# Up factors in three loads, down factors by ScalarE's queue, down products in whole rounds

## The edit

The up factors come in three loads by SyncE's queue: the up-a factors with the first 256 columns of up-b for experts 0 to 3, the other 256 columns, and then experts 4 to 7 whole. The w1 products of the first round are made in two column halves. wi and the first two x rows are one load behind that, in one tensor. The down factors are one load of 640 KB that ScalarE issues once the first of the three has landed. The w2 products go in two whole rounds, chunk by chunk over the four row tiles, each round behind all four w1 copies of its banks, where before they were interleaved with single copies. The merge of row 0 is made in two column halves, and `up(0)` starts with the first. The warm-up has one matmul less. TensorE reads the ids later, and some waits that are implied by others are gone (on `out_made`, on `hidden_made` from row 16 on); for them `row_w1` waits for the relu instead of the up product from row 16 on.

```diff
-WARM_UP = (512,) * 6 + (256,)
+WARM_UP = (512,) * 5 + (256,)
 FIRST = 2
 EARLY = 16
+SLOT_SEEN = EARLY
 LOADED_AHEAD = 4
-PE_LOADED_AHEAD, PE_LOADED_FIRST = 12, 2
+PE_LOADED_AHEAD, PE_LOADED_FROM = 12, 2
...
-        xt_sb = sb("xt_sb", [128, B, S])
+        xt_rest = sb("xt_rest", [128, B - FIRST, S])
...
+        next_sb = sb("next_sb", [128, F + FIRST * S])
+        wi_sb, xt_first = next_sb[:, 0:F], next_sb[:, F:].rearrange("p (j t) -> p j t", j=FIRST)
+
+        def downf(r):
+            return downf_sb[:, r, :]
+
+        def xt(j):
+            return xt_first[:, j, :] if j < FIRST else xt_rest[:, j - FIRST, :]
...
-            for r in range(ROUNDS):
-                sp.dma_start(upf_sb[:, r, :], up_factors[r, :, :]).then_inc(upf_in[r], 16)
-            for r in range(ROUNDS):
-                sp.dma_start(downf_sb[:, r, :], down_factors[r, :, :]).then_inc(downf_in[r], 16)
-            sp.dma_start(wi_sb[:, :], wi_t).then_inc(wi_in, 16)
-            sp.dma_start(xt_sb[:, 0:FIRST, :], xt_0).then_inc(xt_in[0], 16)
+
+            sp.dma_start(upf_sb[:, 0, 0:D + HALF], up_0).then_inc(upf_in[0], 16)
+            sp.dma_start(upf_sb[:, 0, D + HALF:D + F], up_1).then_inc(upf_in[1], 16)
+            sp.dma_start(upf_sb[:, 1, :], up_2).then_inc(upf_in[2], 16)
+            sp.dma_start(next_sb[:, :], wi_and_rows).then_inc(next_in, 16)
             sp.dma_start(wo_sb[:, :, :], wo_t).then_inc(wo_in, 16)
-            sp.dma_start(xt_sb[:, FIRST:EARLY, :], xt_1).then_inc(xt_in[1], 16)
-            sp.dma_start(xt_sb[:, EARLY:B, :], xt_2).then_inc(xt_in[2], 16)
+            sp.dma_start(xt_rest[:, 0:EARLY - FIRST, :], xt_1).then_inc(xt_in[0], 16)
+            sp.dma_start(xt_rest[:, EARLY - FIRST:, :], xt_2).then_inc(xt_in[1], 16)
...
+            act.wait_ge(upf_in[0], 16)
+            act.dma_start(downf_sb[:, :, :], down_factors).then_inc(downf_in, 16)
+
             for e in (0, 2, 4, 6):
                 act.wait_ge(w1_product, e + 1)
-                act.activation(w1[:, e, :], table_bank(e)[:, :], ACT.Copy).then_inc(w1_by_act, 1)
-
-            act.wait_ge(w1_by_dve, 3)
-            act.activation(w1[:, 7, HALF:F], table_bank(7)[:, HALF:F], ACT.Copy).then_inc(w1_by_act, 1)
+                act.activation(w1[:, e, :], table_bank(e)[:, :], ACT.Copy).then_inc(w1_copied[e // TILES], 1)
+
+            act.wait_ge(half_copied, 1)
+            act.activation(w1[:, 7, HALF:F], table_bank(7)[:, HALF:F], ACT.Copy)\
+                .then_inc(w1_copied[1], 1)
 
             def copy_w2(e):
-                act.wait_ge(w2_product[e], 1)
+                act.wait_ge(w2_product[e // TILES], e % TILES + 1)
...
-            def copy_w1(e, columns=F):
+            def copy_w1(e, columns, copied):
                 dve.wait_ge(w1_product, e + 1)
-                dve.tensor_copy(w1[:, e, 0:columns], table_bank(e)[:, 0:columns]).then_inc(w1_by_dve, 1)
+                dve.tensor_copy(w1[:, e, 0:columns], table_bank(e)[:, 0:columns]).then_inc(copied, 1)
 
             def make_row_w1(j):
                 if j == FROM_PSUM:
                     dve.wait_ge(wi_copied, 1)
-                if j >= SLOTS:
-                    dve.wait_ge(up_product, j - SLOTS + 1)
-                dve.scalar_tensor_tensor(
-                    out=row_w1[:, j % SLOTS, :], in0=w1[:, bass.ds(experts[j], 1), :].rearrange("p e f -> p (e f)"),
-                    scalar=ALPHA, in1=wi_sb[:, :] if j < FROM_PSUM else wi_ps[:, :], op0=ALU.mult, op1=ALU.add).then_inc(row_w1_made, 1)
+
+                for cols in (slice(0, HALF), slice(HALF, F)) if j == 0 else (slice(0, F),):
+                    merge = dve.scalar_tensor_tensor(
+                        out=row_w1[:, j % SLOTS, cols],
+                        in0=w1[:, bass.ds(experts[j], 1), cols].rearrange("p e f -> p (e f)"), scalar=ALPHA,
+                        in1=wi_sb[:, cols] if j < FROM_PSUM else wi_ps[:, :], op0=ALU.mult, op1=ALU.add)
+
+                    if j == 0:
+                        merge.wait_op(w1_copied[1], TILES, "sem-ge")
+                    elif j >= SLOT_SEEN:
+
+                        merge.wait_op(hidden_made, j - SLOTS + 1, "sem-ge")
+                    elif j >= SLOTS:
+                        merge.wait_op(up_product, j - SLOTS + 1, "sem-ge")
+                    merge.then_inc(row_w1_made, 1)
...
-            copy_w1(1)
-            copy_w1(3)
-            copy_w1(7, HALF)
-            copy_w1(5)
-            dve.wait_ge(wi_in, 16)
-            dve.wait_ge(w1_by_dve, 4)
-            dve.wait_ge(w1_by_act, 5)
+            copy_w1(1, F, w1_copied[0])
+            copy_w1(3, F, w1_copied[0])
+            copy_w1(7, HALF, half_copied)
+            copy_w1(5, F, w1_copied[1])
+            dve.wait_ge(next_in, 16)
...
-            pe.wait_ge(ids_in, 16)
-            experts = [load_expert(j) for j in range(PE_LOADED_FIRST)]
-
-            for r in range(ROUNDS):
-                pe.wait_ge(upf_in[r], 16)
+            for load, r, begin, end in ((0, 0, 0, HALF), (1, 0, HALF, F), (2, 1, 0, F)):
+                pe.wait_ge(upf_in[load], 16)
                 for i in range(TILES):
                     tile = slice(i * TILE_ROWS, (i + 1) * TILE_ROWS)
-                    pe.matmul(table_bank(r * TILES + i)[:, :], upf_sb[tile, r, 0:D], upf_sb[tile, r, D:D + F],
-                              start=True, stop=True).then_inc(w1_product, 1)
-
-
-            def w2_products(*experts_and_chunks):
-                for e, c in experts_and_chunks:
-                    r, i = divmod(e, TILES)
-                    tile = slice(i * TILE_ROWS, (i + 1) * TILE_ROWS)
-                    product = pe.matmul(table_bank(e)[:, c * D:(c + 1) * D], downf_sb[tile, r, c * 128:(c + 1) * 128],
-                                        downf_sb[tile, r, F:F + D], start=True, stop=True)
-                    if c == CH - 1:
-                        product.then_inc(w2_product[e], 1)
+                    product = pe.matmul(table_bank(r * TILES + i)[:, begin:end], upf_sb[tile, r, 0:D],
+                                        upf_sb[tile, r, D + begin:D + end], start=True, stop=True)
+                    if end == F:
+                        product.then_inc(w1_product, 1)
+
+
+            def w2_products(r):
+                for c in range(CH):
+                    for i in range(TILES):
+                        tile = slice(i * TILE_ROWS, (i + 1) * TILE_ROWS)
+                        product = pe.matmul(table_bank(r * TILES + i)[:, c * D:(c + 1) * D],
+                                            downf(r)[tile, c * 128:(c + 1) * 128], downf(r)[tile, F:F + D],
+                                            start=True, stop=True)
+                        if c == CH - 1:
+                            product.then_inc(w2_product[r], 1)
 
             def up(j):
-                pe.wait_ge(row_w1_made, j + 1)
+
+                pe.wait_ge(row_w1_made, j + 2 if j else 1)
                 if j < SLOTS:
                     pe.wait_ge(w2_copied, COPIES_BEFORE_UP[j])
-                else:
+                elif j < SLOT_SEEN:
                     pe.wait_ge(hidden_made, j - SLOTS + 1)
                 for c in range(CH):
+                    if j == 0 and c == CH // 2:
+                        pe.wait_ge(row_w1_made, 2)
                     product = pe.matmul(up_ps[j % SLOTS][:, c * S:(c + 1) * S],
-                                        row_w1[:, j % SLOTS, c * 128:(c + 1) * 128], xt_sb[:, j, :],
+                                        row_w1[:, j % SLOTS, c * 128:(c + 1) * 128], xt(j),
                                         start=True, stop=True)
                 product.then_inc(up_product, 1)
 
-            def down(j, into):
-                pe.wait_ge(hidden_made, j + 1)
+
+            def down(j, into, hidden_seen):
+                if j + 1 > hidden_seen:
+                    pe.wait_ge(hidden_made, j + 1)
                 for c in range(CH):
                     product = pe.matmul(into, hidden[:, j, c, :],
                                         w2[:, bass.ds(experts[j], 1), c, :].rearrange("p e d -> p (e d)"),
@@ -258,47 +283,32 @@
                     experts.append(load_expert(j + PE_LOADED_AHEAD))
 
 
-
-            pe.wait_ge(downf_in[0], 16)
-            pe.wait_ge(w1_by_act, 1)
-            pe.wait_ge(w1_by_dve, 1)
-            w2_products((0, 0), (1, 0))
-            pe.wait_ge(w1_by_act, 2)
-            w2_products((0, 1), (1, 1), (2, 0))
-            pe.wait_ge(w1_by_dve, 2)
-            w2_products((0, 2), (1, 2), (2, 1), (3, 0))
-            w2_products((0, 3), (1, 3), (2, 2), (3, 1))
-            pe.wait_ge(downf_in[1], 16)
-            pe.wait_ge(w1_by_act, 3)
-            w2_products((4, 0), (2, 3), (3, 2))
-            pe.wait_ge(w1_by_act, 4)
-            w2_products((4, 1), (6, 0), (3, 3))
-            w2_products((4, 2), (6, 1))
-            pe.wait_ge(w1_by_dve, 4)
-            pe.wait_ge(w1_by_act, 5)
-            w2_products((4, 3), (6, 2), (5, 0), (7, 0))
```

(65 more changed lines are left out.)

## The program it belongs to

```python
hidden_i = jnp.einsum('bsd,fd->bsf', x, wi)
hidden_i += ALPHA * jnp.einsum('bsr,fr->bsf', jnp.einsum('bsd,rd->bsr', x, common_wi_a), common_wi_b)
hidden_i += _expert_lora(x, expert_ids, experts_wi_a, experts_wi_b)
hidden_i = jax.nn.relu(hidden_i)
hidden_o = jnp.einsum('bsf,df->bsd', hidden_i, wo)
hidden_o += ALPHA * jnp.einsum('bsr,dr->bsd', jnp.einsum('bsf,rf->bsr', hidden_i, common_wo_a), common_wo_b)
hidden_o += _expert_lora(hidden_i, expert_ids, experts_wo_a, experts_wo_b)
...
return hidden_o
```

## The kernel as it stood

| what | value |
|---|---|
| time, median of 3 (lowest to highest) | 71.63 us (71.06 to 71.86) |
| the profiled execution's own time | 71.29 us |
| its span in the trace | 69.3 us |
| TensorE matmul busy (PE) | 66.2 us, 95% |
| TensorE weight loads busy (PEld) | 62.0 us, 89% |
| VectorE busy (DVE) | 30.0 us, 43% |
| ScalarE busy (ACT) | 26.7 us, 39% |
| GpSimd busy (POOL) | 10.1 us, 15% |
| up products of rows (L245), 256 records | 31.3 us |
| down products of rows (L253), 248 records | 30.3 us |

### Profiler output for the unedited kernel

How to read it: one execution, slowest core, us unless ns; L and a number is a source line. 1 busy time by engine, 2 the same in 40 slices (tenths; PEclk the granted TensorE clock), 3 DMA queues, 4 the chain that set the end, 5 groups by cost and what they waited for, 6 DMA issues and landing times.

```text
span 69.3 us, 1784 instructions
## 1 busy us (share of the span) xinstructions
PE 66.2 (95%) x599; PEld 62.0 (89%) x599; DVE 30.0 (43%) x53; ACT 26.7 (39%) x47; POOL 10.1 (15%) x12
## 2 busy tenths in 40 slices
PE   5999999999999999999999999999999999999960
PEld 2243999999999999999999999999999999999950
DVE  0006898776877735054053252351450450520230
ACT  2406998888866650230330330320311302303300
POOL 1000007999990000000000000000000000000000
PEclk9999999999999999999999999999999999999999
DMA  0999999999100000220220201202202202202111
GB/s 0 284 304 341 428 434 421 430 425 383 43 0 0 0 9 0 76 76 0 82 74 5 76 24 52 80 5 76 76 0 76 80 5 76 77 4 76 56 57 38
DMA packets 4041, 8.23 MB, mean 119 GB/s; under 512 B 450, under 2 KB 2754, under 8 KB 3650
## 3 DMA queue, kind: packets, MB, share of 16 engines
q1 hardware_dynamic: 4032, 8.13, 31.5%
q10 hardware_dynamic: 2, 0.00, 0.0%
HBM read 6.03 MB, written 2.10 MB: 117 GB/s over the span
## 4 chain that ended last, share of the span: by engine, by line
PE 95%; DVE 0%; issue 0%
PE up_ps L245 41%; PE low_ps L253 40%; PE low_ps L213 4%; PE up_ps L225 3%; PE low_ps L233 2%; PE up_ps L233 2%; PE up_ps L253 2%; PE low_ps L225 1%; DVE out_sb L203 0%; PE wi_ps L233 0%; PE wi_ps L225 0%
## 5 line engine op out<-in xcount | busy, mean ns | idle before, releaser
L136 ACT ACTIVATE hidden<-up_ps 128x512 f32<-128x512 f32 x32 | 19.2, 599 | 34.4 <-PE up_ps L245 34.4
L245 PE MATMUL up_ps<-xt_sb,row_w 128*128 128x128 f32 x256 | 31.3, 275 | 0.0
L253 PE MATMUL low_ps<-w,hidden 128*128 x248 | 30.3, 275 | 0.0
L245 PEld LDWEIGHTS up_ps<-xt_sb,row_w 128*128 128x128 f32 x256 | 29.9, 192 | 0.1
L253 PEld LDWEIGHTS low_ps<-w,hidden 128*128 128x128 f32 x248 | 29.0, 192 | 0.0
L165 DVE SCALAR_TENSOR_TENSOR row_w<-w,wi_ps 128x512 f32<-128x512 f32 x29 | 19.8, 683 | 3.2 <-PE up_ps L245 2.9
L175 DVE TENSOR_TENSOR out_sb<-low_ps,x_sb 128x256 f32<-128x256 f32 x15 | 6.4, 425 | 25.8 <-PE low_ps L253 25.8
L116 POOL TENSOR_TENSOR w<-w_raw,wo_sb 128x512 f32<-128x512 f32 x8 | 9.9, 1284 | 10.3 <-ACT w_raw L132 10.3
L213 PE MATMUL low_ps<-const-bfloat16-1.0 128*128 128x512 bf16 (+1 forms) x7 | 2.9, 594 | 0.8 <-PEq L335 0.8
L158 DVE COPY w<-up_ps 128x512 f32<-128x512 f32 x1 | 0.7, 692 | 5.9 <-PE wi_ps L225 5.9
L213 PEld LDWEIGHTS low_ps<-const-bfloat16-1.0 128*128 128x128 bf16 x7 | 0.9, 135 | 2.1 <-issue 2.1
(11 more groups left out here) (20 smaller groups left out, 13.5 us busy)
## 6 DMA issues: line engine op xcount, KB each, us to landing
x_sb<-x SPq DMA_DIRECT2D x2, 1024.0 KB, 12.6
out<-out_sb SPq DMA_DIRECT2D x15, 128.0 KB, 1.7
xt_sb<-xt SPq DMA_DIRECT2D x1, 1024.0 KB, 8.9
xt_sb<-xt SPq DMA_DIRECT2D x1, 896.0 KB, 6.9
upf_sb<-up_factors SPq DMA_DIRECT2D x2, 320.0 KB, 3.1
downf_sb<-down_factors SPq DMA_DIRECT2D x2, 320.0 KB, 4.7
wi_sb<-wi_t SPq DMA_DIRECT2D x1, 256.0 KB, 5.2
wo_sb<-wo_t SPq DMA_DIRECT2D x1, 256.0 KB, 5.2
```

The source lines that it names most:

```text
L136: act.activation(hidden[:, j, :, :].rearrange("p c t -> p (c t)"), up_ps[j % SLOTS][:, :], ACT.Relu).then_inc(hidden_made, 1)
L245: product = pe.matmul(up_ps[j % SLOTS][:, c * S:(c + 1) * S], row_w1[:, j % SLOTS, c * 128:(c + 1) * 128], xt_sb[:, j, :], start=True, sto ...
L253: product = pe.matmul(into, hidden[:, j, c, :], w2[:, bass.ds(experts[j], 1), c, :].rearrange("p e d -> p (e d)"), start=(c == 0), stop=(c ...
```

## Expected

Row 0's start (9.51 us before) was taken to bound the kernel, with TensorE's work behind unchanged: 8.8 by the copies (gain 0.7), 9.4 by the down factors (gain 0.1). It took 0.3 us: 71.3 us, range 70.6 to 72.1.

## Measured

Change in run time: +9.5%.

The changed kernel takes 78.31 us (77.31 to 78.60, six executions) beside 71.18 us of the kernel before on the same chip: a ratio of 1.0955, 95% interval 1.0894 to 1.1017. It is slower by 7.1 us. The ratio leaves out the two slowest executions of the changed kernel, 78.56 and 78.60 us, which count as slow. The profiled execution took 78.33 us, its span is 76.3 us (69.3 before).

The account below looks back on a forecast made before the run.

Parts of the forecast that it names:

- TensorE works without a gap from row 0 on, and only the start of row 0 can move: From row 0's up products to the end: TensorE's 32 up and 32 down rows stay unchanged; only their 9.51 us start moves.
- The down factors land at about 7.5: Opening, ScalarE's load issued at about 3.4 us: 3.0 us to land, 0.8 for twice the bytes, perhaps 0.4 for sharing.
- Two whole rounds of 0.95 us each: Down products before row 0: two whole rounds behind the down factors' landing at about 7.5 put row 0 at 9.4 us.
- The first load is smaller, so the copies end near 7.7: Opening: first load 192 instead of 320 KB, up products about 0.43 us earlier, table copies end near 7.7 instead of 8.19.
- The way to the other side: both queues share evenly, the down factors land after 8.2, 72.3 us: Opening loads: wi, wo and x rows take half the bandwidth, row 0 at 10.1 or later; slower by over 1%: 0.14.

## Looking back

### Why the prediction was wrong

The forecast was 71.3 us (70.6 to 72.1), a small gain; measured were 78.31 us beside 71.18, 9.6% slower by the ratio. **The main cause is that the down factors landed at 11.76 us instead of 6.70: ScalarE's load was issued behind SyncE's queue full of other loads, had its first packet only just before 7 us, and then got a quarter to a half of the transfer engines.** With ScalarE issuing it without the wait, at 1.28 us instead of 3.23, the same load on the same queue landed at 5.8, and the kernel took 73.34 us. With SyncE's later loads held back until it was there, it landed at 8.72. With the loads of the kernel before, and all else of the change kept, the kernel took 72.13 us (70.85 to 72.43 in four executions), 6.2 us less than the changed kernel.

- *TensorE works without a gap from row 0 on, and only the start of row 0 can move.* Right in the first half: an up and two downs took 0.89 and 1.79 us before and after, and the waits dropped there gave nothing to be seen (the first 17 rows took 15.38 us with the down factors back on SyncE's queue, as in the kernel before). But not only the start moved: in the changed kernel those 17 rows took 16.25 us.
- *The down factors land at about 7.5.* This step failed. It took 3.0 us from issue to landing, read from the first load, which had nothing ahead of it, and added 0.8 us for twice the bytes and 0.4 for sharing. The load took 8.53 us, not these 4.2: 3.7 until its first packet, while SyncE's queue worked on what it had been given before (1.51 MB moved by 7 us), and 4.8 beside wo and x rows, at 0.10 to 0.21 MB per us. What stands in a queue at the moment of issue belongs in the sum; the issue times of the kernel before showed nine of SyncE's loads issued by 4.5 us.
- *Two whole rounds of 0.95 us each.* The size is about right at the full clock only: the two rounds (32 records each, of 16 products) took 2.07 us when TensorE was kept busy. In the changed kernel TensorE had no product for 4.2 us and its granted clock was 0.50 when they came: they took 3.80 us, and the first 17 rows 0.87 us more than before. Filling the wait with products of ones, with the loads issued as they were, took 2.05 us off the kernel (in the traces 1.73 us of the rounds and 0.67 of the rows, less a load that landed 0.70 later). This term was missing. The Trainium skill ("TensorE: Matmul & The Clock Gate", section "HAM oscillation — how this bites in real kernels") tells of this pattern: a wait for a transfer lets the clock fall, and the next products run slow. The trace agrees, with 0.50 from 11 to 17 us.
- *The first load is smaller, so the copies end near 7.7.* The first half held: the first products began 0.49 us earlier. The second did not: the factors of experts 4 to 7 came at 5.77 instead of about 4.5, their products took 1.79 us instead of 1.18, and the copies ended at 8.95 instead of 8.19. As these products began only 0.16 us later than before (5.77 for 5.61), most of the 0.76 us is their slower pace. In the changed kernel this is hidden behind the down factors.
- *The way to the other side: both queues share evenly, the down factors land after 8.2, 72.3 us.* The sharing came true, but it is only part of it: the late first packet and the clock were not in it, and the kernel lost 7.1 us where it allowed 0.7.

In the traces the loss splits into 5.0 us of later first down product (11.80 for 6.79, where the down products take over in the chain before), 1.1 us of slower down products (3.80 for 2.72) and 0.9 us of slower first rows. What stays open is why the down factors took 6.4 us from issue to landing as one load even on SyncE's queue, where the kernel took 73.56 us.

### What to carry to other kernels

A load on a second queue is not a load of its own: what the first queue has issued went ahead of it and beside it here. So the load that ends the chain belongs early, and loads that nobody awaits behind it; by the medians, no order of loads tried here was faster than that of the kernel before. A time from issue to landing may be carried over only together with the bytes that were in flight ahead of it. A wait of several us on TensorE can be priced twice, as the wait and as the slower products behind it, and the windows with the granted clock show the second part.

### What the runs showed of the hardware

- The first packet of ScalarE's load came when about as much had moved as SyncE had issued ahead of it: 1.51 MB by 7 us with 1.31 MB ahead in the changed kernel, 0.93 MB by 5.4 us with 1.05 MB ahead when SyncE's later loads were held, and 0.26 MB by 2.8 us with 0.33 MB ahead when ScalarE issued at 1.28 us. That is an order seen in three runs, not a shown mechanism.
- More than what stands ahead of a load can have moved when it lands: with the down factors as one load on SyncE's queue, 2.16 MB had moved when they landed, though up and down factors are 1.31 MB; as two loads of half the size in the kernel before, 1.52 MB had moved at 6.7 us.
- With the first up load split, the engines moved 0.20 MB from 2.8 to 4.4 us in the changed kernel, and 0.39 MB in the kernel before with the split alone, instead of 0.62 MB, while they were counted busy for 75% of that time in the changed kernel. Why is open.
- The w1 products of experts 4 to 7 (eight records) took 1.79 us in the changed kernel and 1.18 us in the kernel before, under a granted clock of 1.00 in both traces: the pace of the records shows a slowness in the opening that this column does not.
- TensorE waited 1.43 and 0.73 us for loads with the down factors back on SyncE's queue, and its granted clock was 0.50 from 9 to 11 us; it waited 1.58 and 1.30 us with SyncE's later loads held, and the granted clock stayed 1.00. What made the difference is open.
